# State scan of a Mamba layer: the drive made by TensorE in PSUM, the product with C and the carry copies by GpSimd

### What is the reference?

```python
def _selective_scan(x, delta, Bm, Cm, A):      # x, delta: B,L,E   Bm, Cm: B,L,16   A: E,16
    h0 = jnp.zeros((x.shape[0], A.shape[0], A.shape[1]), x.dtype)
    def step(h, inp):
        xt, dt, bt, ct = inp
        A_bar = jnp.exp(dt[..., None] * A)
        h = A_bar * h + (dt * xt)[..., None] * bt[:, None, :]
        y = jnp.einsum('ben,bn->be', h, ct)
        return (h, y)
    xs = tuple((jnp.swapaxes(a, 0, 1) for a in (x, delta, Bm, Cm)))
    _, ys = jax.lax.scan(step, h0, xs)
    return jnp.swapaxes(ys, 0, 1)
# delta = softplus(x @ wd1.T @ wd2.T + wd2_b); y = scan + x * W_D
```

### What does the change do?

B is no longer replicated. It is transposed to time-major columns (BT), and VectorE builds from it, once per half, a diagonal 128x128 matrix for each of 8 time blocks and 16 states. delta*x is transposed by TensorE for each tile (dx_t), and copied by ScalarE; in each step eight matmuls of 128x128 with the transposed delta*x as weights and the diagonals as the moving data write the drive to two banks of PSUM in f32, where the scan reads it. GpSimd multiplies the scan's result with C and copies the carry. The join of a tile now stands behind the second scan of the next tile, and the delta of the next tile goes through one PSUM bank in two pieces.

```diff
-        pb = [EE(nc.psum_tensor(f"pb{i}", [128, 512], F32)) for i in range(7)]
+        pall = EE(nc.psum_tensor("pall", [128, 7 * 512], F32))
+        pb = [pall[:, i * 512:(i + 1) * 512] for i in range(7)]
...
-        Brep = arb(0, 8192)
+        diagB = arb(0, 8192).rearrange("p (a n j) -> p a n j", n=16, j=128)
...
-        bbufB = [arb(19968, 512), arb(20480, 512)]
+        dxTB = [arb(19968, 512), arb(20480, 512)]
...
+        pbB = [pall[:, 1024:2048], pall[:, 2048:3072]]
...
         def scan_pe(e):
+            def dx_t(m):
+                e.wait_ge(S["v_dx"], m + 1)
+                e.wait_ge(S["a_dxt"], m)
+                for tb in range(8):
+                    tr = e.transpose(out=ptrb[:, tb * 128:(tb + 1) * 128],
+                                     in_=dxbB[m % 2][:, tb * 128:(tb + 1) * 128],
+                                     identity=idn_sb[:, :])
+                tr.then_inc(S["t_dxt"], 1)
+
+            def drive(m, n):
+                k = 16 * m + n
+                if k >= 2:
+                    e.wait_ge(S["v_scan"], k - 1)
+                if n == 0:
+                    e.wait_ge(S["a_dxt"], m + 1)
+                for tb in range(8):
+                    mm = e.matmul(out=pbB[n % 2][:, tb * 128:(tb + 1) * 128],
+                                  lhsT=dxTB[m % 2][:, tb * 128:(tb + 1) * 128],
+                                  rhs=diagB[:, tb, n, :], start=True, stop=True)
+                mm.then_inc(S["t_b"], 1)
...
                     for n in range(16):
                         k = 16 * m + n
+                        if n < 14:
+                            drive(m, n + 2)
+                        elif ET < 15:
+                            drive(m + 1, n - 14)
                         e.wait_ge(S["v_z"], k + 1)
                         if n == 0:
                             e.wait_ge(S["v_y"], m)
...
-                        if n == 2 and ET < 15:
-                            delta_mm(m + 1)
+                        if ET < 15:
+                            if n in (1, 6):
+                                delta_mm(m + 1, n // 6)
+                            elif n == 12:
+                                dx_t(m + 1)
...
         def scan_dve(e, own):
...
+                for tb in range(8):
+                    e.tensor_tensor(out=diagB[:, tb, :, :],
+                                    in0=idn_sb[:, :].unsqueeze(1).broadcast_to((128, 16, 128)),
+                                    in1=BT[:, tb, :].unsqueeze(2).broadcast_to((128, 16, 128)),
+                                    op=ALU.mult).then_inc(S["v_dg"], 1)
...
                         e.wait_ge(S["a_ex"], k + 1)
-                        e.wait_ge(S["v_b"], k + 1)
+                        e.wait_ge(S["t_b"], k + 1)
+                        if k >= 2:
+                            e.wait_ge(S["v_z"], k - 1)
+                        init = 0.0 if half == 0 else hcar[:, ET, n:n + 1]
                         e.tensor_tensor_scan(out=hbufB[n % 2][:, :], data0=AbarB[n % 2][:, :],
-                                             data1=bbufB[n % 2][:, :],
-                                             initial=hcar[:, ET, n:n + 1], op0=ALU.mult,
+                                             data1=pbB[n % 2], initial=init, op0=ALU.mult,
                                              op1=ALU.add).then_inc(S["v_scan"], 1)
-                        if n + 2 < 16:
-                            drive(m, n + 2)
...
+                        if n == 1 and ET > 0:
+                            join(m - 1)
+                        if n == 10 and ET < 15:
+                            dx(m + 1)
...
+        def scan_pool(e):
+            for k in range(512):
+                n = k % 16
+                e.wait_ge(S["v_scan"], k + 1)
+                e.wait_ge(S["a_rep"], 32 * (k // 256 + 1))
+                if k < 256:
+                    e.tensor_copy(out=hcar[:, k // 16, n:n + 1],
+                                  in_=hbufB[n % 2][:, HT - 1:HT])
+                if k >= 2:
+                    e.wait_ge(S["t_y"], k - 1)
+                e.tensor_tensor(out=zbufB[n % 2][:, :], in0=hbufB[n % 2][:, :],
+                                in1=Crep[:, n * 1024:(n + 1) * 1024],
+                                op=ALU.mult).then_inc(S["v_z"], 1)
```

More of the change, by code:

```diff
@@ L39 @@
     "t_rep", "a_rep", "d_x1", "t_dt", "a_e1", "a_dt", "v_dx", "a_ex", "v_b",
-    "v_scan", "v_z", "t_y", "v_y", "d_yg",
+    "v_scan", "v_z", "t_y", "v_y", "d_yg", "t_bt", "a_bt", "v_dg", "t_dxt",
+    "a_dxt", "t_b", "p_hc",
     "d_yl", "t_sk", "a_sk", "v_g", "t_o", "v_o", "d_os",
@@ L697, in build_program @@
         yraw = xfl[:, 2048:2560].bitcast(BF16)
+        BT = xfl[:, 2560:2624].bitcast(BF16).rearrange("p (a n) -> p a n", n=16)
+        pbB = [pall[:, 1024:2048], pall[:, 2048:3072]]
         def half_cols(m):
@@ L715, in scan_pe, with delta_mm @@
         def scan_pe(e):
-            def delta_mm(m):
-                e.wait_ge(S["a_e1"], 2 * m)
+            def delta_mm(m, b2):
+                e.wait_ge(S["a_e1"], 2 * m + b2)
                 off = (m // 16) * HT
[L719 to L723, removed]
@@ L725, in scan_pe @@
-            for half in range(2):
-                for r in range(64):
-                    n, si, b2 = r // 4, (r // 2) % 2, r % 2
+                e.matmul(out=pb[6][:, :], lhsT=wd2_sb[:, m % 16, :],
+                         rhs=dbc[0:64, off + b2 * 512:off + (b2 + 1) * 512],
+                         start=True, stop=True).then_inc(S["t_dt"], 1)
+            def dx_t(m):
[6 more added lines that the diff above has]
+                tr.then_inc(S["t_dxt"], 1)
@@ L728, in scan_pe @@
+            for half in range(2):
+                if half:
+                    e.wait_ge(S["v_y"], 16)
+                for tb in range(8):
+                    off = half * HT + tb * 128
+                    tr = e.transpose(out=ptrb[:, tb * 16:(tb + 1) * 16],
+                                     in_=bmt[:, off:off + 128], identity=idn_sb[0:16, 0:16])
+                tr.then_inc(S["t_bt"], 1)
+                for r in range(32):
+                    n, b2 = r // 2, r % 2
                     off = half * HT + b2 * 512
-                    src = (bmt, cmt)[si]
@@ L730, in scan_pe @@
                     if half or r >= 2:
-                        e.wait_ge(S["a_rep"], 64 * half + r - 1)
+                        e.wait_ge(S["a_rep"], 32 * half + r - 1)
                     e.matmul(out=pb[2 + b2][:, :], lhsT=selr_sb[:, n, :],
-                             rhs=src[:, off:off + 512], start=True,
+                             rhs=cmt[:, off:off + 512], start=True,
                              stop=True).then_inc(S["t_rep"], 1)
-                delta_mm(16 * half)
+                delta_mm(16 * half, 0)
@@ L736, in scan_pe @@
+                delta_mm(16 * half, 1)
+                e.wait_ge(S["a_bt"], half + 1)
+                dx_t(16 * half)
+                e.wait_ge(S["v_dg"], 8 * (half + 1))
+                e.wait_ge(S["a_rep"], 32 * (half + 1))
+                drive(16 * half, 0)
+                drive(16 * half, 1)
                 for ET in range(16):
@@ L747, in scan_pe, with delta @@
                         mm.then_inc(S["t_y"], 1)
-                        if n == 2 and ET < 15:
-                            delta_mm(m + 1)
+                        if ET < 15:
[3 more added lines that the diff above has]
+                                dx_t(m + 1)
         def scan_act(e):
-            def delta(m):
+            def delta(m, b2):
                 j = m % 2
-                e.wait_ge(S["t_dt"], m + 1)
                 if m >= 2:
@@ L757, in delta @@
                     e.wait_ge(S["v_dx"], m - 1)
[L758 to L761, removed]
+                e.wait_ge(S["t_dt"], 2 * m + b2 + 1)
+                e.activation(out=deltaB2[j][:, b2 * 512:(b2 + 1) * 512],
+                             in_=pb[6][:, :], func=AF.Exp,
+                             bias=vecs[:, 16 + m % 16:17 + m % 16]).then_inc(S["a_e1"], 1)
+                if b2 == 0:
+                    return
                 e.wait_ge(S["a_e1"], 2 * (m + 1))
@@ L764, in delta, with dx_t @@
                              bias=1.0).then_inc(S["a_dt"], 1)
+            def dx_t(m):
+                e.wait_ge(S["t_dxt"], m + 1)
+                if m >= 2:
+                    e.wait_ge(S["t_b"], 16 * (m - 1))
+                e.copy(out=dxTB[m % 2][:, :], in_=ptrb[:, :]).then_inc(S["a_dxt"], 1)
             def decay(m, n):
@@ L776, in scan_act @@
                     e.wait_ge(S["v_z"], 256)
-                for r in range(64):
-                    n, si, b2 = r // 4, (r // 2) % 2, r % 2
-                    dst = (Brep, Crep)[si]
-                    off = n * 1024 + b2 * 512
-                    e.wait_ge(S["t_rep"], 64 * half + r + 1)
-                    e.copy(out=dst[:, off:off + 512], in_=pb[2 + b2][:, :]).then_inc(S["a_rep"], 1)
-                delta(16 * half)
+                e.wait_ge(S["t_bt"], half + 1)
```

(62 more changed lines are left out.)

### What did one profiled run look like?

One profiled execution on the slowest core, in us unless ns is written; L12 is line 12 of the kernel. 1 busy time (PEld: TensorE's weight loads), 2 busy tenths in 40 slices (PEclk: granted clock), 3 DMA queues, 4 the chain that ended last, 5 costly groups with the idle time before them and its releaser, 6 DMA issues.

```text
span 6086.7 us, 38212 instructions; the slowest of 8 cores (6006.2 to 6086.7 us)
## 1 busy us (share of the span) xinstructions
PE 2688.4 (44%) x9858; PEld 989.7 (16%) x9858; DVE 2987.8 (49%) x3720; ACT 1469.6 (24%) x2194; POOL 12.5 (0%) x18
## 2 busy tenths in 40 slices
PE   1197563573222222322222258372552577761362
PEld 0042211220000000000000023131220334430121
DVE  0300113457999998699999801312343133331332
ACT  1010020134333333433333211101111344440120
POOL 0000000000000000000000000000000000000000
PEclk9597655675555555555555579696775667765676
DMA  6303212210000000000000052326104200006313
GB/s 172 133 6 111 97 55 90 83 39 4 11 7 7 11 7 11 4 11 7 7 11 7 9 123 83 124 83 166 56 28 133 47 15 15 15 15 218 86 45 135
DMA packets 187800, 347.76 MB, mean 57 GB/s; under 512 B 29013, under 2 KB 38229, under 8 KB 186822
## 3 DMA queue, kind: packets, MB, share of 16 engines
q1 hardware_dynamic: 172950, 311.12, 14.7%
q0 software_dynamic: 14640, 34.21, 3.3%
HBM read 274.32 MB, written 104.86 MB: 62 GB/s over the span
## 4 chain that ended last, share of the span: by engine, by line
DVE 38%; PE 27%; DMA 15%; issue 9%; ACT 4%; POOLq 2%; DVEq 2%; SPq 1%; ACTq 0%; POOL 0%
DVE arena L822 19%; DMA xblk<-scr_x 6%; DVE arena L831 5%; PE pb L571 4%; DMA scr_x<-xblk 2%; PE pb L621 2%; POOLq L197 2%; PE pb L956 2%; PE pb L889 2%; PE pb L1087 2%; PE pb L529 2%; PE pb L879 2%; PE pb L975 2%; PE pb L966 2%; DVE arena L436 1%
## 5 line engine op out<-in xcount | busy, mean ns | idle before, releaser
L822 DVE TENSOR_TENSOR_SCAN arena<-arena,hcar 128x1024 bf16<-128x1024 f32 x512 | 1200.0, 2344 | 0.0
L744 PE MATMUL pb<-arena,idn_sb 128*128 128x512 bf16 x1024 | 517.8, 608 | 1508.7 <-DVE arena L831 1508.7
L771 ACT ACTIVATE arena<-xblk,Aneg 128x1024 f32<-128x1024 f32 x256 | 294.0, 1148 | 697.4 <-DVE arena L822 697.4
L771 ACT ACTIVATE arena<-arena,Aneg 128x1024 f32<-128x1024 f32 x256 | 293.8, 1148 | 679.5 <-DVE arena L822 679.3
L744 PEld LDWEIGHTS pb<-arena,idn_sb 128*128 128x128 bf16 x1024 | 70.1, 104 | 1956.4 <-issue 1956.4
L831 DVE TENSOR_TENSOR arena<-arena 128x1024 bf16<-128x1024 bf16 x512 | 350.8, 685 | 11.4 <-DVE arena L822 11.4
L571 PE MATMUL pb<-xnbf,arena 128*128 128x512 bf16 x1024 | 264.7, 428 | 128.3 <-DMA arena<-scr_M 76.6
L1228 DVE TENSOR_REDUCE vecs<-pb 128x1 f32<-128x128 f32 x256 | 74.7, 292 | 412.6 <-PE pb L1140 353.9
L956 PE MATMUL pb<-arena 128*128 128x512 bf16 x512 | 128.6, 418 | 322.8 <-DVE arena L1032 241.6
L347 ACT ACTIVATE arena<-xblk 128x4096 bf16<-128x4096 f32 x24 | 86.8, 3617 | 693.7 <-DMA xblk<-scr_x 693.7
L368 PE MATMUL pb<-arena,ones_b 128*1 128x512 bf16 x192 | 84.2, 617 | 379.3 <-ACT arena L347 379.3
(11 more groups left out here) (176 smaller groups left out, 3900.1 us busy)
## 6 DMA issues: line engine op xcount, KB each, us to landing
xblk<-scr_x SPq DMA_DIRECT2D x64, 2048.0 KB, 8.0
scr_x<-xblk SPq DMA_DIRECT2D x24, 2048.0 KB, 6.8
arena<-scr_x SPq DMA_DIRECT2D x8, 2048.0 KB, 21.9
scr_x<-arena SPq DMA_DIRECT2D x8, 2048.0 KB, 15.2
xblk<-x_in SPq DMA_DIRECT2D x4, 2048.0 KB, 10.5
arena<-scr_M SPq DMA_DIRECT2D x4, 2048.0 KB, 12.5
scr_x<-arena SPq DMA_DIRECT2D x16, 512.0 KB, 2.6
scr_yg<-xblk SPq DMA_DIRECT2D x32, 256.0 KB, 2.0
```

The costliest lines, as they stand in the source:

```text
L744: mm = e.matmul(out=pb[b2][:, :], lhsT=idn_sb[:, :], rhs=zbufB[n % 2][:, b2 * 512:(b2 + 1) * 512], start=n == 0, stop=n == 15)
L771: e.activation(out=AbarB[n % 2][:, :], in_=deltaB2[m % 2][:, :], func=AF.Exp, scale=Aneg[:, m % 16, n:n + 1]).then_inc(S["a_ex"], 1)
L822: e.tensor_tensor_scan(out=hbufB[n % 2][:, :], data0=AbarB[n % 2][:, :], data1=bbufB[n % 2][:, :], initial=hcar[:, ET, n:n + 1], op0=ALU.mult,
```

### How long did it take before?

| | before |
|---|---|
| time, median of 3 runs | 6076.82 us (6059.13 to 6119.82) |
| profiled execution: time, span | 6088.33 us, 6086.7 us |
| VectorE (DVE) busy in the span | 2987.8 us (49%) |
| TensorE (PE) busy | 2688.4 us (44%) |
| ScalarE (ACT) busy | 1469.6 us (24%) |
| GpSimd (POOL) busy | 12.5 us, 18 instructions |
| scans (L822): 512, mean | 1200.0 us, 2344 ns |
| first and last scan start | 1398.1 us, 3488.3 us |
| granted TensorE clock, 1500 to 2400 us | 0.50 |
| share of the chain that ended last: scans, product with C (L831) | 19%, 5% |

### What happened to the run time?

Change in run time: -12.4%.

| | before | after |
|---|---|---|
| time, median | 6067.98 us (6036.39 to 6119.82, 4 runs) | 5400.43 us (5321.72 to 5410.53, 4 runs) |
| ratio of the times | | 0.876, 95% interval 0.866 to 0.887 |
| profiled execution: time, span | 6088.33 us, 6086.7 us | 5321.72 us, 5320.2 us |
| span of core 6 | 6039.9 us | 5320.2 us |
| VectorE busy | 2987.8 us | 2353.9 us |

In some executions after, the cores of one die ran at a lower granted clock and took some 70 to 90 us longer; the ratio leaves them out and rests on the two undisturbed ones, 5321.72 us (the profiled execution) and 5321.82 us.

What follows compares the result with a forecast made beforehand. VectorE was taken to limit the scan stage before, a ring through double buffers to set the step after; 6077 us less 614 us (512 steps, 3.9 to 2.7 us) less 41 us at start-up gave about 5420 us, range 5280 to 5680.

Steps and rivals of the forecast that it cites:

- The prediction's sum: Whole kernel: 512 steps times (3.9 - 2.7) us is 614 us, plus 41 us at start-up, taken off 6077 us.
- The step after, forecast 2.7 us: Scan stage of the changed kernel: 2.7 us per step, above VectorE's own 2.51 us because the double buffers tie engines together.
- a ring of scan, product, sum and the next drive: Scan stage after: double buffers make these four wait on each other in a circle, so a step takes 2.7 us.
- the forecast floor of 2.51 us: VectorE's remaining work per step after: scan 2.34 us plus 2.71/16 us for each tile's multiply and two joins.
- TensorE's work, forecast 2.2 to 3.06 us per step: Eight 128-column matmuls with weight loads plus two 512-column ones: 2.2 us if loads overlap, 3.06 us if nothing does.
- GpSimd's product, taken as at most 2.7 us: Product with C on GpSimd: may take four times VectorE's 0.685 us, 2.7 us, without changing the step.
- The estimate of 2.25 us: GpSimd's product per step: half of the skill's 4497 ns for 2048 elements; no profile row shows it.
- The step before, taken as 3.9 us: Scan stage of the old kernel: 3.9 us per step as the mean over 512 steps, tile multiply and join included.
- The start-ups, forecast 41 us less: Replication of B goes, 51 of 102 us, with about 10 us of new start-up work beside it.
- The way to slower: GpSimd's product, carry copy and handoffs take 4.2 us per step: 512 x 0.3 us more, about 6190 us; slower: chance 0.05.

### Why was the prediction right?

**The main cause.** VectorE was the limit of the scan stage (busy 917 of 980 us of the first half before), and the change took two multiplies and the carry copy per step off it and put them where they run beside the scan. A step, from one scan's start to the next, was 3.99 us before and 2.655 us after, 680 us of the 716 us that the stage lost on core 6. With all of the change but the product, which VectorE kept, the stage lost 500 of 717 us on core 0 and VectorE went from scan to product to scan without a gap (2.78 us from scan to scan, 2.28 us of it the scan); with the product on GpSimd too it lost them all. The 500 us include VectorE's waits in front of the joins of the tiles, 42.0 us before, which no run takes apart from the drive.

**What the prediction did not see.** It took GpSimd's product as free as long as it stays under 2.7 us, whatever VectorE does. That holds only because the drive goes to PSUM. With GpSimd doing the product and the drive left as a VectorE multiply in SBUF, the kernel took 6547 us, 8% more than before: scan and product no longer ran side by side at their own lengths, and in the second half the scan's record grew from 2.34 to 4.21 us. With the drive in PSUM the scan reads one of its two inputs from SBUF instead of both, and scan (2.29 us) and product (2.12 us) run side by side at full speed. The Trainium skill, SBUF — State Buffer, section "Who interferes with whom", states that a VectorE instruction with two SBUF inputs contends with a GpSimd instruction that reads SBUF, and that one with at most one, outside the 2-port modes, does not; both sentences agree with these records. The prediction's sum was right with this condition left unsaid: the change happens to meet it, and on this point the prediction was lucky.

**The step after, forecast 2.7 us.** Measured 2.655 us. The reason given was a ring of scan, product, sum and the next drive. The step that failed is that reason: in most steps only scan and product are in the ring, through two state buffers (2.29 + 2.12 us and the handoffs make 4.84 us for two steps). A third buffer took the scans' waits for GpSimd from 43.7 to 3.8 us and the step to 2.55 us, near the forecast floor of 2.51 us, with all of TensorE's work in place. Sum and next drive count for little: the scans waited 27.0 us for the drive in the whole stage of 1426 us, and with half of the drive's matmuls left out the stage changed by 2.8 us (at a granted clock of 0.53 instead of 0.67, so that run alone would not show it).

**TensorE's work, forecast 2.2 to 3.06 us per step.** Eight matmuls with their loads took 1.06 us and the two sums 1.01 us, 2.07 us, in stretches at the lower clock (the two sums took 1.01 us before too, at a granted clock of 0.50, 1.2 GHz); a quarter of a 512-column matmul's 608 ns was too much for a 128-column one in a row of eight. TensorE had room, so the error cost nothing.

**GpSimd's product, taken as at most 2.7 us.** Measured 2.13 us (median). The estimate of 2.25 us, half of the 4497 ns that the Trainium skill, GPSIMD Engine Reference, section 3.1, gives for 2048 f32 elements, is 6% above that.

**The step before, taken as 3.9 us.** Measured 4.02 and 3.96 us from first to last scan. This term of the sum was mis-sized: 512 x 0.09 us, some 45 us more gain, and the step after, 0.045 us shorter than forecast, gives another 23 us. VectorE's wait for the last sum of each tile, 1.27 us in front of the join, was left out of it; that alone is 0.08 us per step, 42.0 us in all. The row of before, at the end of a tile on core 6:

```profile
2369.80 1.41 DVE L842 SCALAR_TENSOR_TENSOR xblk<-xblk,vecs,pb 128x512 bf16<-128x512 bf16 x2 [1.27 <-PE pb L744]
```

**The start-ups, forecast 41 us less** (half of the replication gone, some new work). They fell by 35 us (52.2 to 32.9 us and 55.4 to 39.4 us).

**The time.** The forecast started from the median of 6077 us; the core compared here had a span of 6039.9 us before. That is 37 us, and the gain was 720 instead of 655 us: together the 100 us between the forecast of 5420 us and the 5322 us of the profiled execution.

**The way to slower**, 4.2 us per step on GpSimd, did not come: GpSimd's product and carry copy took 2.13 and 0.18 us. It is about what the product took (4.12 us, first half) where the drive stayed in SBUF.

Left open: in each tile VectorE still waits about 2 us in front of the scan of the last state. In the trace the decay of that state stands on ScalarE behind the copy of the transposed delta*x, and its drive on TensorE behind the transposes. Moving them was not tried.

### What carries over to other kernels?

An instruction moved to GpSimd is free only if it runs beside what VectorE does meanwhile: look at how many operands VectorE's instructions read from SBUF; here, moving one of the scan's two to PSUM is what let both engines run. A slower engine may take work three times as long, as long as its time stays under the step of the engine that sets the pace, and there are enough buffers: here, with two, the ring of scan and product set the step (2.655 us), with three it was nearly VectorE's own work (2.55 us). Where parts of a change can be taken apart, run each alone: here all but the product brought 500 us, the product without the drive in PSUM cost 474 us, and all together brought 717 us. And when work is taken off TensorE to see whether it counts, read the granted clock with it: here half of the drive's matmuls went and TensorE was busy nearly as long.

### What did the runs show of the hardware?

- Where VectorE's instruction had two SBUF inputs, VectorE and GpSimd shut each other out, and the profile shows this as length, not as waiting: with both scan inputs in SBUF, the product's record was 4.12 us in the first half and the scan's 4.21 us in the second, with almost no idle time before the scans (2.0 and 0.0 us in all). In the rows read, whoever started first went on, and the record of the other lasted longer. In the kernel after it is seen once per tile: the multiply of delta and x, with two SBUF inputs, went from 1.22 to between 1.2 and 1.45 us, and a carry copy of 0.18 us beside it to 1.18 us.
- The scan takes the same time with its drive in PSUM as f32 (2.35 us, with the carry) and in SBUF as bf16 (2.34 us); a constant start value in place of a column of SBUF makes it 0.06 us shorter (2.286 against 2.346 us, medians).
- The granted TensorE clock was 0.50 in the stage before and 0.67 with the new matmuls, a mean of stretches at 1.2 and at 2.4 GHz: the eight drive matmuls of a step took 1.06 us in some and 0.61 us in others. It was 0.53 with half of them left out, and 0.54 with the product on VectorE, where the steps were longer.
